# An attention block and a mixture of eight experts on one core: the experts written out instead of a loop

## The chip, the cores and the metric

The kernel runs on one core of a Trainium2 chip. The metric is the device time of one execution in microseconds (us). The names of the engines are those of the profile: PE is the matrix engine (PEld its weight loads), DVE the vector engine, ACT the scalar engine, POOL the general engine, SP the engine that issues most DMA transfers. Each engine runs its own list of instructions; they meet only through semaphores.

## The reference

The input `x` is 16 x 256 x 512 in f32. A gated attention layer against a context of the same shape comes first, then a gated mixture of experts. The expert part, cut to what matters:

```
scores = jax.nn.softmax(xt @ Wr, axis=-1)          # 4096 tokens, 8 experts
G, idx = jax.lax.top_k(scores.T, k)                # k = 1024 tokens for each expert
X_in = xt[idx]
h = jax.nn.gelu(jnp.einsum('ekd,edh->ekh', X_in, W1) + b1[:, None, :], approximate=False)
X_e = jnp.einsum('ekh,ehd->ekd', h, W2) + b2[:, None, :]
contrib = (G[..., None] * X_e).reshape(E * k, D)
out = jnp.zeros((N, D), dtype=x.dtype).at[idx.reshape(-1)].add(contrib)
```

Each expert has a first layer of 512 x 2048 and a second of 2048 x 512, over the 1024 tokens that score highest for it.

## The kernel before, in words

There are three phases: attention over the 16 rows of the batch, the selection of 1024 tokens for each expert, and the experts, from about 940 us to the end. Only the third is touched.

Everything is f32, made from products of two parts: each factor is split into a high part in the matrix engine's format and a low remainder, and three products (high by high, high by low, low by high) are summed. ACT makes the high part (a copy that rounds), DVE the low one (a subtraction).

For an expert `e` the hidden width of 2048 is walked in 8 pairs of blocks (`p`, `PAIRS` is 8). The first layer of a pair is done by seven products instead of eight (`product(e, p, at)`, `at` from 0 to 6, six matmuls of 128 x 512 each, L1714), whose factors are sums of blocks of the weights and of the tokens. Between the products DVE forms sums of the results in the banks (`sum_of`, L1550): product 4 waits for its sum 1, product 5 for its sums 2 and 3, the products 0 to 2 of the next pair for the last sums of this one. Before its sum 1 of pair 0 DVE has to do `w1_sum(e, 1)`, four additions of weights of the next pair (L1491 to L1498). ACT keeps the first product aside and applies the gelu. In experts 0 to 6 DVE also looks for the next expert's tokens (`find_tokens`, in pairs 0 to 3), and PE places them (L1774).

The second layer has 32 steps of 12 matmuls (L1724): the first half of the tokens between the products of the pairs, the second half behind them in 16 rounds `r`, with the last two steps taken together (`layer2_end`). In these rounds the rows of the next expert are transposed (L1688), copied, split and summed. At the end ACT scales the four tiles of `y` by the gates (`y_scale`, L1352), DVE adds the bias (`y_add`, L1558, four at the end of each half), and POOL scatters the rows into the output, after it has gathered those of the next expert. SP loads the weights two blocks ahead, each when DVE has done with the buffer.

The order of the work on each engine is written out by hand in a function `expert(e, last)` that each of the five engines has, and all five hand it to `experts(eng, expert)` (L1178). There the engine runs a loop of its own over experts 0 to 6 (`eng.Fori`), with `e` in a register, and then the code of expert 7 once more behind it, with `last` true. With `e` in a register, each value that a wait compares with (such as `7 * n + 2 + 7` with `n = 8 * e + p`) is worked out by instructions of the engine. The loop has no barrier: the engines jump back each when it gets there. Some code ahead of the loop prepares expert 0.

Of the kernel before, what the change touches and what calls it, by code (L numbers as in the profile page):

```python
# [22 lines left out]
EXPERTS = 8  # L23
# [1082 lines left out]
def expert_phase(nc, a, out, rows_dram, ident, tanh_g, raw1, raw2, w1_in, w2_in, index, b1, numbers, psum, sb_all,  # L1106
# [6 lines left out]
    LAST_E = EXPERTS - 1  # L1113
    with ctx:
# [62 lines left out]

        def experts(eng, expert):  # L1178

            with eng.Fori(0, LAST_E) as e:  # L1180
                expert(e, False)
            expert(LAST_E, True)

        @block.sync
        def _(sp):
            def expert(e, last):
                for p in range(PAIRS):
                    if p + 2 < PAIRS or not last:
                        sp.wait_ge(w1_ready, PAIRS * e + p + 1)
                        sp.sem_inc(passed)  # L1190
                        load_pair(sp, a, raw1, w1_in, e + (p + 2) // PAIRS, (p + 2) % PAIRS)
                    for s in (2 * p, 2 * p + 1):
                        sp.wait_ge(w2_ready, STEPS * e + s + 1)
                        sp.sem_inc(passed)
                        load_rows(sp, a, raw2, w2_in, e, s + 2)
                    if p == 3:
                        sp.wait_ge(y_out, 8 * e + 8)
                        sp.sem_inc(passed)
                        sp.dma_start(b2[:], a["L0_ffn_b2"][e].partition_broadcast(P)).then_inc(b2_in, 16)
                for s in range(HB, STEPS):  # L1200
                    if s + 2 < STEPS or not last:
                        sp.wait_ge(w2_ready, STEPS * e + s + 1)
                        sp.sem_inc(passed)
                        load_rows(sp, a, raw2, w2_in, e + (s + 2) // STEPS, (s + 2) % STEPS)

            experts(sp, expert)

        @block.gpsimd
        def _(pool):
# [33 lines left out]
            def expert(e, last):  # L1243
# [11 lines left out]
                scatter(e, 1)  # L1255

            experts(pool, expert)

        @block.scalar
        def _(act):  # L1260
# [108 lines left out]
            def expert(e, last):  # L1369
# [47 lines left out]
                for t in range(STILES):  # L1417
                    y_scale(e, 1, t)

            experts(act, expert)  # L1420

        @block.vector
# [407 lines left out]
```

## Time and profile before

| what | us |
|---|---|
| median of 3 runs | 2338.19 |
| lowest and highest of the runs | 2335.06, 2341.09 |
| the profiled execution | 2345.22 |
| its span, first to last instruction | 2343.1 |
| PE busy in it | 2195.1 |
| DVE, ACT, POOL busy | 1416.2, 1245.8, 414.3 |

The busy time of PE is nearly the span, and it is counted over matmuls that overlap, so it cannot be set against the speed of the engine at its peak. What the page's row of 40 slices says of the granted clock is 9 tenths or more nearly everywhere, but for the selection phase around 900 us. The idle time of other engines says nothing by itself here: what counts is time in which PE starts no matmul. Times in the timeline are from the start of the span.

### The profile page before, as it was taken

The page shows a single profiled execution, that of the slowest core. Times are in us where ns is not written, and L with a number is a line of the kernel's source. Part 1 is how long each engine was busy: PE and PEld are TensorE (multiplying, and loading weights), DVE is VectorE, ACT ScalarE, POOL GpSimd, SP SyncE. Part 2 cuts the span into 40 slices and gives each one's busy share as a digit, 9 for nine tenths or more (in the row PEclk, how much of TensorE's full clock was granted, in tenths as well). Part 3 has the DMA queues.
Part 4 walks back from the last instruction along what each step waited for, and adds up shares of the span by engine and source line. Part 5 has one row for each costly group of instructions (what it writes and reads, how often), then busy time and mean ns, then how long its engine had stood idle before and what let it go on. Part 6 is the DMA issues. An engine that isn't in the chain of part 4 may idle for free.

```text
span 2343.1 us, 42611 instructions
## 1 busy us (share of the span) xinstructions
PE 2195.1 (94%) x12247; PEld 1894.1 (81%) x12247; DVE 1416.2 (60%) x3437; ACT 1245.8 (53%) x2349; POOL 414.3 (18%) x375
## 2 busy tenths in 40 slices
PE   6999999999999971899999999999999999999997
PEld 5999999999999960688788788788788788788886
DVE  3455545555545537765866866866767757757654
ACT  3566655565556620545555546546546546546543
POOL 2122322222232121002102102102102102102102
PEclk8899999999999965899999999999999999999999
DMA  4344434344333311134324424334334334334314
GB/s 155 90 118 132 122 99 117 110 124 122 111 110 113 99 66 46 52 96 114 87 94 118 96 85 120 92 95 113 92 95 114 87 95 122 78 95 122 95 47 97
DMA packets 147745, 236.28 MB, mean 101 GB/s; under 512 B 21312, under 2 KB 54224, under 8 KB 147536
## 3 DMA queue, kind: packets, MB, share of 16 engines
q1 hardware_dynamic: 132880, 199.50, 29.2%
q0 software_dynamic: 14656, 34.37, 7.7%
q8 instruction: 85, 1.39, 0.2%
q14 instruction: 124, 1.02, 0.1%
HBM read 149.77 MB, written 33.69 MB: 78 GB/s over the span
## 4 chain that ended last, share of the span: by engine, by line
PE 54%; DVE 3%; issue 2%; ACT 0%; DVEq 0%; POOL 0%; ACTq 0%; POOLq 0%
PE bank L1724 28%; PE bank L1714 24%; PE bank L1688 1%; DVE h_second L1550 1%; DVE y L1558 0%; DVE x_lo L1457 0%; PE bank L1774 0%; DVE h_lo L1526 0%; DVE h_first L1550 0%; DVE w_lo L1518 0%; POOL out_x L1233 0%; ACT y L1352 0%; ACT w_hi L1307 0%; DVE column L144 0%; DVE token L149 0%
## 5 line engine op out<-in xcount | busy, mean ns | idle before, releaser
L1724 PE MATMUL bank<-w_hi,h_hi 128*128 128x512 f32 x1024 | 401.9, 392 | 2.5 <-DVE w_lo L1518 2.4
L1724 PE MATMUL bank<-w_hi,h_lo 128*128 128x512 f32 x1024 | 399.0, 390 | 0.0
L1724 PE MATMUL bank<-w_lo,h_hi 128*128 128x512 f32 x1024 | 398.9, 390 | 0.0
L1714 PE MATMUL bank<-x_hi,w_hi 128*128 128x512 f32 x896 | 358.2, 400 | 25.5 <-DVE h_second L1550 15.3
L1714 PE MATMUL bank<-x_hi,w_lo 128*128 128x512 f32 x896 | 350.6, 391 | 0.0
L1714 PE MATMUL bank<-x_lo,w_hi 128*128 128x512 f32 x896 | 350.4, 391 | 0.0
L499 DVE CUSTOM_DVE_ANT_0 E<-bank,mask 128x128 f32<-128x128 f32 (+1 forms) x512 | 162.7, 355 | 241.0 <-PE bank L658 238.8
L473 ACT ACTIVATE ET<-bank 128x384 f32<-128x384 f32 x256 | 124.3, 486 | 217.9 <-PE bank L667 217.5
L1714 PEld LDWEIGHTS bank<-x_hi,w_hi 128*128 128x128 f32 x896 | 169.0, 189 | 75.4 <-DVE h_second L1550 28.1
L1724 PEld LDWEIGHTS bank<-w_hi,h_hi 128*128 128x128 f32 x1024 | 192.4, 188 | 43.9 <-DVE h_lo L1526 3.5
L1724 PEld LDWEIGHTS bank<-w_hi,h_lo 128*128 128x128 f32 x1024 | 192.3, 188 | 40.2
L1724 PEld LDWEIGHTS bank<-w_lo,h_hi 128*128 128x128 f32 x1024 | 192.4, 188 | 38.7
L1714 PEld LDWEIGHTS bank<-x_hi,w_lo 128*128 128x128 f32 x896 | 168.9, 189 | 36.3
L1714 PEld LDWEIGHTS bank<-x_lo,w_hi 128*128 128x128 f32 x896 | 169.3, 189 | 33.0
L1518 DVE TENSOR_TENSOR w_lo<-w_raw,w_hi 128x512 fp32r<-128x512 f32 x256 | 175.5, 686 | 17.1 <-ACT w_hi L1307 16.8
L1214 POOL COPY picks_in<-index 128x4 uint32 (+1 forms) x16 | 5.1, 321 | 935.9 <-DVE index L1583 565.5
L1307 ACT ACTIVATE w_hi<-w_raw 128x512 fp32r<-128x512 f32 x256 | 158.5, 619 | 19.1 <-DMA w_raw<-in_L_ffn_W 18.8
L1233 POOL DMA_INDIRECT out_x<-y,picks_out x64 | 120.2, 1879 | 257.5 <-DVE y L1558 235.7
L1341 ACT ACTIVATE h_second<-h_second,b 128x512 f32<-128x512 f32 x128 | 92.8, 725 | 126.3 <-DVE h_second L1550 126.0
L667 PE MATMUL bank<-ident,E 128*128 128x128 f32 x768 | 136.0, 288 | 15.9 <-ACT E L418 15.8
L1526 DVE TENSOR_TENSOR h_lo<-h_second,h_hi 128x512 fp32r<-128x512 f32 x128 | 88.4, 691 | 100.7 <-ACT h_hi L1318 99.0
L1318 ACT ACTIVATE h_hi<-h_second 128x512 fp32r<-128x512 f32 x128 | 80.9, 632 | 115.9 <-PE bank L1724 101.1
(232 smaller groups left out, 4787.7 us busy)
## 6 DMA issues: line engine op xcount, KB each, us to landing
w_raw<-in_L_ffn_W SPq DMA_DIRECT2D x256, 256.0 KB, 2.7
w_raw<-in_L_ffn_W SPq DMA_DIRECT2D x64, 512.0 KB, 4.1
K_stacked<-KT_hi SPq DMA_DIRECT2D x256, 64.0 KB, 2.2
Q_stacked<-QT_hi SPq DMA_DIRECT2D x256, 64.0 KB, 2.0
token_rows<-rows SPq DMA_DIRECT2D x16, 520.0 KB, 3.2
xin<-in_x SPq DMA_DIRECT2D x16, 512.0 KB, 3.6
cin<-in_ctx SPq DMA_DIRECT2D x16, 512.0 KB, 4.7
K_stacked<-KT_lo SPq DMA_DIRECT2D x128, 64.0 KB, 2.0
```

The lines of the kernel that those rows point to most:

```text
L473: act.activation(ET[n % 2][:], PT[n % 2][:, 0:3 * P], ACT.Copy).then_inc(et_done, 1)
L499: ins = dve.tensor_tensor_reduce(out=E[e][:, lo:hi], in0=S[e][:, lo:hi], in1=mask[:, (1 - t) * P:2 * P], scale=-SCALE, scalar=-MASKED, op0 ...
L667: ins = pe.transpose(PT[n % 2][:, k * P:(k + 1) * P], E[n % 2][:, k * P:(k + 1) * P], ident[:])
L1233: pool.indirect_dma_start(out=out_rows, out_offset=bass.IndirectOffsetOnAxis(ap=picks_out[th][:, t:t + 1], axis=0), in_=y[:, t, :], in_off ...
L1307: act.activation(w2_hi[s % RING][:], raw2[s % 2][:], ACT.Copy).then_inc(w2_hi_done, 1)
L1318: act.activation(h_hi[s % RING][:], src[:] if s < HB else src, ACT.Copy).then_inc(h_hi_done, 1)
L1341: act.activation(tile, tile, ACT.Gelu, bias=b1[:, bass.ds(e, 1), m]).then_inc(h_done, 1)
L1518: dve.tensor_tensor(w2_lo[s % RING][:], raw2[s % 2][:], w2_hi[s % RING][:].bitcast(F32), ALU.subtract).then_inc(w2_ready, 1)
L1526: dve.tensor_tensor(h_lo[s % RING][:], src, h_hi[s % RING][:].bitcast(F32), ALU.subtract).then_inc(h_ready, 1)
L1550: dve.tensor_tensor(to, x, z, op).then_inc(sums, 1)
L1714: ins = pe.matmul(ACC[at][:, :], l[:, k, :], r[:, x, k, :], start=(at in OPEN and i == 0), stop=(i == 5), skip_group_check=True)
L1724: return pe.matmul((R, Q)[th][t][:, :], x[s % RING][:, cols], w[s % RING][:, :], start=(m == 0 and n == 0), stop=(m == HB - 1 and n == 2))
```

## The change

The loop goes. Each engine gets the code of the eight experts one behind the other, with `e` a number of the program that writes the code, so every value of a wait and every address is a constant. The experts' functions are the same. All lines behind L1179 move up by one.

```diff
         def experts(eng, expert):
 
-            with eng.Fori(0, LAST_E) as e:
-                expert(e, False)
-            expert(LAST_E, True)
+            for e in range(EXPERTS):
+                expert(e, e == LAST_E)
```

On PE, the place between two experts: the last matmuls of the second layer (L1724) and the first of the next expert's first layer (L1714). Before, with the entry of the loop and its head first, and its end below:

```order
L1180 UNCONDITIONAL_BRANCH
L1180 ISA
L1699 ISA
L1701 REGISTER_ALU
L1714 MATMUL bank<-x_hi,w_hi 128x512
L1714 MATMUL bank<-x_lo,w_hi 128x512
...
L1724 MATMUL bank<-w_lo,h_hi 128x512
L1724 MATMUL bank<-w_hi,h_lo 128x512
L1180 REGISTER_ALU
L1180 COMPARE_AND_BRANCH
L1714 MATMUL bank<-x_hi,w_hi 128x512
L1714 MATMUL bank<-x_lo,w_hi 128x512
```

From the compare and branch PE goes back to the L1699 of the head six times, and falls through to the matmul below it, expert 7's first, once. After, the same place has nothing in between:

```order
L1723 MATMUL bank<-w_hi,h_hi 128x512
L1723 MATMUL bank<-w_lo,h_hi 128x512
L1723 MATMUL bank<-w_hi,h_lo 128x512
L1713 MATMUL bank<-x_hi,w_hi 128x512
L1713 MATMUL bank<-x_lo,w_hi 128x512
L1713 MATMUL bank<-x_hi,w_lo 128x512
```

Nothing has changed its place among the matmuls; the branch and the register instructions ahead of the products are gone.

On DVE, the same boundary: the last additions to `y` (L1558), the four sums of weights (L1491 to L1498) and sum 1 (L1550, `h_second<-first_product`). Before, head and end of the loop:

```order
L1487 ISA
L1491 TENSOR_TENSOR w_sums<-w_raw 128x256
L1492 TENSOR_TENSOR w_sums<-w_raw 128x256
L1493 ISA
L1495 TENSOR_TENSOR w_sums<-w_sums,w_raw 128x256
L1496 REGISTER_ALU
L1498 TENSOR_TENSOR w_sums<-w_sums,w_raw 128x256
L1534 ISA
L1550 TENSOR_TENSOR h_second<-first_product,bank 128x512
...
L1558 SCALAR_TENSOR_TENSOR y<-b,gate,y 128x512
L1180 REGISTER_ALU
L1180 COMPARE_AND_BRANCH
```

After, in one piece:

```order
L1557 SCALAR_TENSOR_TENSOR y<-b,gate,y 128x512 x4
L1490 TENSOR_TENSOR w_sums<-w_raw 128x256
L1491 TENSOR_TENSOR w_sums<-w_raw 128x256
L1494 TENSOR_TENSOR w_sums<-w_sums,w_raw 128x256
L1497 TENSOR_TENSOR w_sums<-w_sums,w_raw 128x256
L1549 TENSOR_TENSOR h_second<-first_product,bank 128x512
```

The operations keep their order here too; the waits' own instructions are gone with the registers.

## Rows read from the trace of the kernel before

**Rows 1.** The page: span and instructions; busy time of each engine.
```profile
span 2343.1 us, 42611 instructions
...
PE 2195.1 (94%) x12247; PEld 1894.1 (81%) x12247; DVE 1416.2 (60%) x3437; ACT 1245.8 (53%) x2349; POOL 414.3 (18%) x375
```

**Rows 2.** Windows: start:end, length, then busy us by engine, clock, DMA.
```profile
1299.50:1472.80 173.30, 170.16 (x784) 138.46 (x784) 118.96 (x197) 94.54 (x151) 24.96 (x20) 1.00 0.39 100
```

**Rows 3.** Waits of PE from 960 us on: total us, times, longest.
```profile
PE bank L1714 <- DVE h_second L1550: 15.3, 20, 1.0
PE bank L1724 <- DVE w_lo L1518: 2.4, 6, 0.6
PE bank L1714 <- issue: 1.8, 4, 0.6
PE bank L1714 <- ACT y L1352: 1.3, 1, 1.3
```

**Rows 4.** Timeline of PE, boundary into trip 2: start, us, instruction, [idle before <- releaser].
```profile
1298.98 0.39 PE L1724 MATMUL bank<-w_hi,h_lo 128*128 128x512 f32 x1
1299.78 0.49 PE L1714 MATMUL bank<-x_hi,w_hi 128*128 128x512 f32 x1 [0.41 <-issue]
...
1306.12 0.50 PE L1714 MATMUL bank<-x_hi,w_hi 128*128 128x512 f32 x1 [0.61 <-DVE h_second L1550]
...
1308.67 0.51 PE L1714 MATMUL bank<-x_hi,w_hi 128*128 128x512 f32 x1 [0.90 <-DVE h_second L1550]
...
1315.21 0.50 PE L1714 MATMUL bank<-x_hi,w_hi 128*128 128x512 f32 x1 [0.77 <-DVE h_second L1550]
```

**Rows 5.** Timeline of PE, boundaries into trips 1, 3 and 6.
```profile
1126.04 0.39 PE L1724 MATMUL bank<-w_hi,h_lo 128*128 128x512 f32 x1
...
1135.58 0.51 PE L1714 MATMUL bank<-x_hi,w_hi 128*128 128x512 f32 x1 [0.90 <-DVE h_second L1550]
...
1472.35 0.39 PE L1724 MATMUL bank<-w_hi,h_lo 128*128 128x512 f32 x1
1472.85 0.49 PE L1714 MATMUL bank<-x_hi,w_hi 128*128 128x512 f32 x1
...
1991.91 0.39 PE L1724 MATMUL bank<-w_hi,h_lo 128*128 128x512 f32 x1
...
2001.41 0.50 PE L1714 MATMUL bank<-x_hi,w_hi 128*128 128x512 f32 x1 [0.90 <-DVE h_second L1550]
```

**Rows 6.** Timeline of PE, from trip 6 into expert 7.
```profile
2164.76 0.39 PE L1724 MATMUL bank<-w_hi,h_lo 128*128 128x512 f32 x1
2164.99 0.39 PE L1714 MATMUL bank<-x_hi,w_hi 128*128 128x512 f32 x1
...
2172.94 0.47 PE L1714 MATMUL bank<-x_hi,w_hi 128*128 128x512 f32 x1 [0.99 <-DVE h_second L1550]
```

**Rows 7.** Timeline of DVE, boundary into trip 2.
```profile
1299.12 2.73 DVE L1558 SCALAR_TENSOR_TENSOR y<-b,gate,y 128x512 f32<-128x512 f32 x4
1303.80 0.42 DVE L1491 TENSOR_TENSOR w_sums<-w_raw 128x256 f32<-128x256 f32 x1 [1.95 <-issue]
...
1305.38 0.68 DVE L1550 TENSOR_TENSOR h_second<-first_product,bank 128x512 f32<-128x512 f32 x1
```

**Rows 8.** Timeline of DVE, from trip 6 into expert 7.
```profile
2164.87 2.74 DVE L1558 SCALAR_TENSOR_TENSOR y<-b,gate,y 128x512 f32<-128x512 f32 x4
2167.52 0.42 DVE L1491 TENSOR_TENSOR w_sums<-w_raw 128x256 f32<-128x256 f32 x1
...
2169.10 0.68 DVE L1550 TENSOR_TENSOR h_second<-first_product,bank 128x512 f32<-128x512 f32 x1
```

**Rows 9.** DMA queue of code: 1299.5:1472.8, 2166:2343.1, 1300:1301; packets, MB, share.
```profile
q8 instruction: 9, 0.15, 0.3%
...
q8 instruction: 5, 0.08, 0.2%
...
q8 instruction: 1, 0.02, 6.3%
```

## The prediction

> **What bounds the kernel now.** I read the page first, then the stretches by trip, the list of waits, and last the start times around the places where one expert ends and the next begins. The page says that the matrix engine (PE) is busy for 94% of a span of 2343.1 us [rows 1]. The reader is to see there that no other engine can set the pace: whatever the change gives or takes must show as time in which PE starts no matmul. The expert loop makes 7 trips, and from one to the next it takes (1991.91 - 1126.04)/5 = 173.2 us [rows 5]; expert 7 stands behind it as straight code. A stretch of 173.3 us has PE busy for 170.16 us and DVE, the next engine, for 118.96 us, at a granted clock of 1.00 [rows 2]. So about 3 us in a trip are open at all. The waits say what they are: PE stood 15.3 us for DVE's `h_second`, 2.4 us for `w_lo`, 1.8 us for "issue" (nothing that the profile shows) and 1.3 us for `y` [rows 3]. "Issue" is the strange one, so I went to where it falls: the first matmul of a trip.
>
> **What a trip boundary costs.** Matmuls of 512 columns start 0.227 us apart while nothing holds PE (in [rows 6] 2164.99 less 2164.76). At the boundary into trip 2 the last matmul of expert 1 starts at 1298.98 and the first of expert 2 at 1299.78, 0.80 us later; 24 matmuls on, product 4 waits for DVE until 1306.12, and product 5 (the 31st matmul) starts at 1308.67 [rows 4]. That wait for DVE is not of PE's making. DVE ended four `y` additions at about 1301.85 (start 1299.12 and 2.73 us), and then did nothing for 1.95 us, again "issue", until `w_sums` at 1303.80 [rows 7]; the sum that product 4 waits for stands fifth behind that gap. Both engines had their next inputs. What they had in common is a taken jump back to the head of the loop.
>
> The trace has its own control for this. Between trip 6 and expert 7 the compare and branch is executed too, but falls through. There PE goes from 2164.76 to 2164.99 without a pause [rows 6], and DVE, whose `y` additions start at 2164.87 and take 2.74 us, has `w_sums` at 2167.52 without a gap [rows 8]. Product 4 then waits for nothing, and product 5 starts at 2172.94 [rows 6]. This is the order of work that the changed kernel has at all seven boundaries, before `find_tokens`, which only experts 0 to 6 have, comes into DVE's row.
>
> **The change part by part.** (1) *Taken jumps go.* I count from the start of the last matmul of one expert to the start of product 5 of the next, since behind product 5 the two cases run alike. Falling through: 2172.94 - 2164.76 = 8.18 us. Jumping: 1135.58 - 1126.04 = 9.54 at the first boundary, 1308.67 - 1298.98 = 9.69 at the second, 2001.41 - 1991.91 = 9.50 at the sixth [rows 4, 5]. The differences are 1.36, 1.51 and 1.32, a mean of 1.40 us. Seven trips make six jumps back, and I take these three (the first, the second and the last) for all: 6 x 1.40 = 8.4 us. Part of it is PE's own stop, part DVE's, and a little is the slow restart after each.
>
> (2) *Registers go.* By the order of instructions the loop body has 102 register and semaphore instructions of their own on PE, 152 on DVE, 188 on ACT, 22 on POOL and 67 on SP, expert 7 none: all waits are against constants then. About 7 x 531 = 3,700 executed instructions disappear. I cost this at nothing. What hides it is the queue in front of each engine: DVE's five operations up to the sum take 2167.52 to 2169.10 = 1.58 us in expert 7 with no such instruction between them, and behind the gap in the loop 1303.80 to 1305.38 = 1.58 us with three [rows 7, 8]. If that cover were gone somewhere it would be a gain: the nearest bound is PE's 2.4 us for `w_lo` near the end of the trips [rows 3], whose chain runs through SP, ACT and DVE.
>
> (3) *The wait behind product 5 stays.* Product 5 itself needs two sums from DVE in a row (0.90 us idle in the loop, 0.99 us in expert 7 [rows 4, 6]), and in experts 0 to 6 `find_tokens` makes DVE late for the second pair (0.77 us at 1315.21 [rows 4]). DVE has the same work there and starts it relative to PE as before, so I take 0 for both. This is what is late next, once the jump no longer is.
>
> **The sum.** 2345.22 us is the profiled execution's own time (2343.1 of span and 2.1 around it). 2345.22 - 8.4 = 2336.8 us. The median of the three runs is 2338.19, 7.0 us under the profiled one, and nothing in the difference hangs on the profiler, so the forecast for runs is 2338.19 - 8.4 = 2329.8, rounded 2330 us: 0.36% faster. What a measurement of this kernel can tell from no change is about 0.3%, 7.0 us, so the forecast lies just outside.
>
> **The rivals.** *The stop of DVE stays, or something takes its place.* If DVE's 1.95 us came not from the jump but from work that the profile doesn't show, PE would only lose its own stop and wait longer at product 4; the end of the chain, product 5, would not move. Gain 0 to 1.6 us (six times PE's smallest stop, 1472.35 to 1472.85 less 0.227 = 0.27 [rows 5]), 2337 us. For it: product 4 waits for DVE at the second boundary. Against it: [rows 8] has the same operations and no gap. "Advanced Engine Details and Errata" of the Trainium skill, section "Control Flow Timing", speaks for this end of it: a compare and branch takes some 108 ns, so that seven of them would be worth an estimated 0.8 us. The trace does not bear it out for a jump that is taken, whose gap is 1.95 us on DVE [rows 7], and does for one that falls through, which shows none [rows 8].
>
> *Code doesn't come fast enough (slower).* In straight code each engine runs over the edge of a piece every 25 us or so. If PE had to stand for the transfer, at 1.0 us a piece [rows 9], 7 experts with about 6 pieces each would cost 42 us, less the 8.4: 2338 + 34 = 2372 us. It decides from one visible piece in five on (8.4 us). Against it: expert 7 has 5 such pieces, and PE's only idle row near its start is the one for DVE; the waits list has 1.8 us of "issue" in four cases, all at the jumps [rows 3].
>
> *More than the boundary.* SP's copies start a little sooner after DVE's word without their register work, and the wait for `w_lo` goes: 8.4 + 2.4 = 10.8 us, 2327 us. If the second pair in (3) also came earlier, by up to 7 x 0.77 = 5.4 us, 2322 us. For it: those chains pass four engines. Against it: the equal 1.58 us in (2).
>
> *The change doesn't do what it says:* excluded, since the order has no branch and no register instruction left in the experts.
>
> **How the numbers follow.** Forecast 0.68, stop stays or moves 0.16, code too slow 0.06, more than the boundary 0.10. The three medians spread over 6 us, and the gain of the forecast lies between 7 and 10 us, so I give it 0.78 to come out beyond 0.3%: faster 0.68 x 0.78 + 0.10 = 0.63. Within 0.3%: 0.15 + 0.16 = 0.31. Slower 0.06. The range takes the whole of the forecast, the larger gain of the third rival and most of the first: 2323 to 2338 us.
>
> **What would show it.** Right: no "issue" row on PE or DVE at any expert's start; a period of 173.2 - 1.4 = 171.8 us from expert to expert; product 4 without a wait and product 5 waiting about 1.0 us in all eight; PE busy within 2 us of before; pieces of code about a quarter fewer. Wrong: PE rows with "issue" within an expert (code too slow); a period of 173; or a wait at product 5 that has grown by what product 0 and 4 lost. A gain beyond 10 us would say that (2) is not free.

## The result, and the profile after

The kernel with the experts written out takes 2326.45 us (median of 9 runs, 2319.13 to 2333.20) against 2336.84 us for the kernel before in the same rounds (9 runs, 2330.39 to 2342.06). The ratio is 0.9959 with a 95% interval of 0.9939 to 0.9978: faster by 0.41%, or 9.6 us (5.1 to 14.3). The ratio is taken over all runs; the two medians are 10.4 us apart. The forecast was 8.4 us.

The page of the kernel after: span and instructions, busy time of each engine, and the two queues that bring code.

```profile
span 2324.7 us, 38693 instructions
...
PE 2180.0 (94%) x12247; PEld 1885.5 (81%) x12247; DVE 1416.1 (61%) x3437; ACT 1246.9 (54%) x2349; POOL 428.6 (18%) x375
...
q8 instruction: 69, 1.13, 0.2%
q14 instruction: 91, 0.75, 0.1%
```

The engines execute the same operations as in [rows 1]; 3,918 instructions are gone (42,611 - 38,693), all of them of the sequencers. The code queues move 160 pieces where the page of before has 85 and 124, 209 in all.

The timeline of PE after, at the boundary into expert 2, answers [rows 4] (lines are one lower, since the file is a line shorter):

```profile
1289.31 0.39 PE L1723 MATMUL bank<-w_hi,h_lo 128*128 128x512 f32 x1
1289.54 0.39 PE L1713 MATMUL bank<-x_hi,w_hi 128*128 128x512 f32 x1
...
1297.49 0.47 PE L1713 MATMUL bank<-x_hi,w_hi 128*128 128x512 f32 x1 [0.99 <-DVE h_second L1549]
...
1304.11 0.50 PE L1713 MATMUL bank<-x_hi,w_hi 128*128 128x512 f32 x1 [0.92 <-DVE h_second L1549]
```

The first product follows 0.23 us behind the last matmul, product 4 has no row with idle time, and product 5 starts 8.18 us behind the last matmul. All seven boundaries read 8.17 or 8.18 us; before, the six with a jump read 9.49 to 9.71, a mean of 9.60. DVE at the same place, for [rows 7]:

```profile
1289.46 2.73 DVE L1557 SCALAR_TENSOR_TENSOR y<-b,gate,y 128x512 f32<-128x512 f32 x4
1292.11 0.42 DVE L1490 TENSOR_TENSOR w_sums<-w_raw 128x256 f32<-128x256 f32 x1
...
1293.69 0.68 DVE L1549 TENSOR_TENSOR h_second<-first_product,bank 128x512 f32<-128x512 f32 x1
```

The gap of 1.95 us ahead of `w_sums` is gone. What is left of PE's waits in the experts, for [rows 3]:

```profile
PE bank L1713 <- DVE h_second L1549: 13.2, 14, 1.0
PE bank L1723 <- DVE w_lo L1517: 2.8, 5, 1.1
```

Fourteen waits for `h_second` instead of 20, and nothing on "issue" or `y`.

**Where the 18.4 us between the two traces are.** The spans are further apart (2343.1 and 2324.7) than the medians. From product 5 of expert 0 to product 5 of expert 7 it takes 2172.94 - 962.27 = 1210.67 us before and 2155.07 - 953.37 = 1201.70 after: 9.0 us, at the place of the change. The end differs by 0.5 us. The other 8.9 us lie ahead of that, in code that is the same in both: the first product of expert 0 starts at 944.2 us before and at 935.2 after. Windows of two stretches of the attention phase, before (busy us of PE, PEld, DVE, ACT, POOL with counts; then granted clock, DMA share, GB/s):

```profile
130.00:430.00 300.00, 295.05 (x2211) 279.50 (x2210) 154.19 (x606) 178.13 (x420) 80.47 (x72) 0.97 0.41 117
430.00:730.00 300.00, 295.03 (x2191) 279.70 (x2190) 152.24 (x598) 176.96 (x417) 80.42 (x72) 0.95 0.40 112
```

and after:

```profile
130.00:430.00 300.00, 294.81 (x2247) 279.45 (x2247) 157.76 (x622) 181.67 (x429) 83.58 (x75) 0.99 0.43 119
430.00:730.00 300.00, 294.96 (x2192) 279.65 (x2191) 152.71 (x602) 176.75 (x417) 78.47 (x71) 0.95 0.41 115
```

PE is busy for the same 295 us, but gets 2211 matmuls done in the first stretch before and 2247 after, at a granted clock of 0.97 and 0.99. A difference of two single traces would have credited the change with twice what it does. Whether the clock differs by chance is taken up in the last experiments.

### The profile page after: what moved, and what is told of

Same layout as the page of the kernel before. It is cut to its first block, busy times and chain, and to the rows that moved or that the text cites. A ratio compares the mean times of both kernels' runs of the same rounds, so it can differ in the third digit from the quotient of the medians.

```text
span 2324.7 us, 38693 instructions
## 1 busy us (share of the span) xinstructions
PE 2180.0 (94%) x12247; PEld 1885.5 (81%) x12247; DVE 1416.1 (61%) x3437; ACT 1246.9 (54%) x2349; POOL 428.6 (18%) x375
## 4 chain that ended last, share of the span: by engine, by line
PE 54%; DVE 2%; issue 1%; ACT 1%; DMA 0%; POOL 0%; DVEq 0%; ACTq 0%; SPq 0%; POOLq 0%
PE bank L1723 28%; PE bank L1713 25%; PE bank L1687 1%; DVE h_second L1549 0%; DMA w_raw<-in_L_ffn_W 0%; DVE h_lo L1525 0%; DVE w_lo L1517 0%; DVE xs L1478 0%; ACT h_hi L1317 0%; PE bank L1773 0%; DVE h_first L1549 0%; ACT h_first L1340 0%; POOL out_x L1232 0%; DVE slot L1571 0%; DVE w_lo L1510 0%
## 5 line engine op out<-in xcount | busy, mean ns | idle before, releaser
L1232 POOL DMA_INDIRECT out_x<-y,picks_out x64 | 132.4, 2069 | 258.8 <-DVE y L1557 237.4
L1213 POOL COPY picks_in<-index 128x4 uint32<-128x4 uint32 x16 | 5.6, 352 | 911.5 <-DVE index L1582 541.4
```

Of the source, the lines that this page charges most:

```text
L1232: pool.indirect_dma_start(out=out_rows, out_offset=bass.IndirectOffsetOnAxis(ap=picks_out[th][:, t:t + 1], axis=0), in_=y[:, t, :], in_off ...
```

## The experiments

All runs are variants of the two kernels; what is compared is read from their traces at the boundaries, where a reading of the same kernel repeats to 0.2 us, and not from single times, which differ by 10 us. "Stretch" is the time from the start of the last matmul of an expert to the start of product 5 of the next; "period" the mean time from expert to expert between the first and the last boundary.

**One engine loops, the others are written out.** The edit, with PE as the example:

```diff
+            if eng is nc.tensor:
+                with eng.Fori(0, LAST_E) as e:
+                    expert(e, False)
+                expert(LAST_E, True)
+            else:
                 for e in range(EXPERTS):
                     expert(e, e == LAST_E)
```

> Only PE keeps the loop, the four other engines have the experts written out. Theory A (each engine pays for its own taken jump, and the two stops partly lie over each other): PE stops 0.3 to 1.4 us at its first matmul of a trip, DVE has no gap, product 4 has no wait; from the last matmul of an expert to product 5 of the next about 8.18 + 0.7 + 0.1 = 9.0 us, a period of 172.4 us. Rival B (the cost lies in DVE's jump alone): 8.2 us and 171.6, as in the kernel written out. Rival C (the register instructions cost, spread over the expert): the period is longer, but the stretch at the boundary is 8.2 us.

> Only DVE keeps the loop. Theory A: DVE stands 1.7 to 2.0 us before w_sums, PE has no stop at its first matmul, and product 4 waits for DVE for about 1.9 - 0.6 = 1.3 us (0.6 us is what DVE had to spare where the loop falls through); last matmul to product 5 about 9.5 us, a period of 172.9 us. The prices of this run and of the one with PE's loop add up to about 2.1 us where both together cost 1.5: they are not to be added. Rival B (DVE's jump alone): 9.7 us, the whole price. Rival C (registers): no gap before w_sums, a longer period.

> Only ACT keeps the loop. Theory A: ACT stands some 2 us between its last y and first_product, of which 0.7 us it would have waited for PE anyway; sum 1 needs first_product, so product 4 may come 0 to 0.7 us late: 8.2 to 8.9 us, a period of 171.6 to 172.3 us. Rival C (register instructions cost, spread): ACT has the most of them (188 in a trip), so this would be the slowest of the four runs with one loop.

> Only SP and POOL keep the loop. Theory A: nobody waits for them at the boundary, so 8.2 us and a period of 171.6 us as written out, and the scatter's end as before. Rival D (copies issued with registers come later and delay w_lo): waits of PE for w_lo grow by up to 1 us in a trip.

| who loops | stretch, mean of six | period |
|---|---|---|
| nobody (the kernel after) | 8.18 | 171.6 |
| PE | 9.00 | 172.5 |
| DVE | 9.68 | 173.3 |
| ACT | 8.19 | 171.8 |
| SP and POOL | 8.18 | 172.0 |
| all (the kernel before) | 9.60 | 173.1 |

With PE alone, its timeline has the stop at the first product and nothing at product 4:

```profile
1283.09 0.39 PE L1728 MATMUL bank<-w_hi,h_lo 128*128 128x512 f32 x1
1284.09 0.49 PE L1718 MATMUL bank<-x_hi,w_hi 128*128 128x512 f32 x1 [0.61 <-issue]
...
1292.10 0.50 PE L1718 MATMUL bank<-x_hi,w_hi 128*128 128x512 f32 x1 [0.90 <-DVE h_second L1554]
```

With DVE alone, DVE has the gap, and PE stands at product 4 for longer than with all engines looping, since it has not been held up itself:

```profile
1302.08 0.44 DVE L1495 TENSOR_TENSOR w_sums<-w_raw 128x256 f32<-128x256 f32 x1 [1.76 <-issue]
...
1304.51 0.47 PE L1718 MATMUL bank<-x_hi,w_hi 128*128 128x512 f32 x1 [1.21 <-DVE h_second L1554]
1307.12 0.47 PE L1718 MATMUL bank<-x_hi,w_hi 128*128 128x512 f32 x1 [0.99 <-DVE h_second L1554]
```

Theory A said 9.0 and 9.5 us for the two and got 9.00 and 9.68; rival B (DVE's jump alone) said 8.2 and 9.7, so it has the second and misses the first. The prices are 0.82 and 1.50 us, and 1.42 where all engines jump: DVE's jump alone costs all that the six boundaries cost, and PE's own stop lies within it. (That 1.50 is more than 1.42 is product 5's wait, 0.99 us idle where PE's code is written out and 0.90 where it loops.) With ACT looping, ACT stands for 2.06 us at the same place, where it stands 0.67 us in the kernel after, but its `first_product` comes early enough:

```profile
1287.52 0.60 ACT L1329 ACTIVATE first_product<-bank 128x512 f32<-128x512 f32 x1 [2.06 <-PE bank L1718]
```

The row names a bank as what ended ACT's wait, not "issue", so a jump can hide behind another name. Rival C (register instructions spread over the expert) expected the longest period with ACT, which has the most of them (188 in a trip). Its period is 171.8 us, and 171.6 in a second execution, against 172.5 with PE and 173.3 with DVE. Rival D cannot be refused by one run: with SP and POOL looping PE waits 5.1 us for `w_lo`, against 2.8 in the kernel after and 3.9 with ACT looping, and the period is 0.4 us longer. These waits come out differently in each execution of a kernel (2.8 and 1.1 in the two of the kernel after), so this is at most a hint.

**Registers without a jump.** Two experts in a trip:

```diff
-            with eng.Fori(0, LAST_E) as e:
+            with eng.Fori(0, LAST_E - 1, 2) as e:
                 expert(e, False)
+                expert(e + 1, False)
+            expert(LAST_E - 1, False)
             expert(LAST_E, True)
```

> All engines loop over experts 0 to 5 with two experts in a trip (three trips, two jumps back, into experts 2 and 4), and experts 6 and 7 are straight behind it. Inside a trip e still lies in a register: the boundaries into experts 1, 3 and 5 have register instructions and no jump. Theory A (jumps): stretch from the last matmul to product 5 of 8.2 us at the boundaries into 1, 3, 5, 6 and 7, and 9.6 us into 2 and 4; with registers alone nothing. Rival C (register instructions, or e in a register at all): into 1, 3 and 5 it stays near 9.6 us, or the periods without a jump stay over 172 us.

The stretches are, from the first boundary on, 8.09, 9.68, 8.08, 9.99, 8.08, 8.18 and 8.18 us. DVE inside a trip (into expert 1) and across a jump (into expert 2) in this one trace:

```profile
1121.54 2.73 DVE L1560 SCALAR_TENSOR_TENSOR y<-b,gate,y 128x512 f32<-128x512 f32 x4
1124.19 0.42 DVE L1493 TENSOR_TENSOR w_sums<-w_raw 128x256 f32<-128x256 f32 x1
...
1292.90 2.73 DVE L1560 SCALAR_TENSOR_TENSOR y<-b,gate,y 128x512 f32<-128x512 f32 x4
1297.55 0.43 DVE L1493 TENSOR_TENSOR w_sums<-w_raw 128x256 f32<-128x256 f32 x1 [1.92 <-issue]
```

So it is the jump and not the register. With registers the stretch is even 0.09 us shorter. PE passes both jumps without a stop, and the stretches are 9.68 and 9.99 all the same: DVE's gap is 1.92 us at the first and 2.25 at the second. Within the trip, PE waits once for 1.85 us for `w_lo` ahead of the jump into expert 4, longer than the 1.1 us that it waits at most in the kernel after; one trace doesn't say why. At the second jump product 3 also waits 0.66 us for ACT's `first_product`, so ACT's jump is not always early enough.

**A jump over one instruction.** In the written-out kernel, between two experts, on every engine:

```diff
             for e in range(EXPERTS):
                 expert(e, e == LAST_E)
+                if e < LAST_E:
+                    with eng.Fori(0, 2):
+                        eng.sem_inc(turned_back)
```

> The experts are written out, and between two of them each engine runs a loop of two trips around one increment of an own semaphore, so it takes one jump back over a single instruction. Theory A2 (the price of a taken jump is the fetch of code that is no longer at hand): the near jump costs little, below 0.4 us on DVE, which had 0.6 us to spare, so the stretch stays at 8.2 to 8.4 us and the period at 171.6. Rival E (any taken jump empties what the engine has read ahead and costs 1.7 to 2 us): 9.6 us and 173.1, as with the loop over the experts.

All stretches are 8.17 or 8.18 us, the period is 171.7, and DVE's next sum stands without a gap:

```profile
1284.25 2.73 DVE L1561 SCALAR_TENSOR_TENSOR y<-b,gate,y 128x512 f32<-128x512 f32 x4
1286.90 0.42 DVE L1494 TENSOR_TENSOR w_sums<-w_raw 128x256 f32<-128x256 f32 x1
```

The additions ahead of it run for 2.7 us while the sequencer can already be busy with the loop, so this bounds the near jump only from above. Hence the same with 41 trips, on DVE alone (`if e < LAST_E and eng is nc.vector`, `Fori(0, 41)`):

> The experts written out, and on DVE alone, between two experts, a loop of 41 trips around one increment of a semaphore: 40 jumps back over one instruction. The four additions to y ahead of it (2.7 us) can hide at most 2.7 us of it, which left open what the two-trip loop cost. Theory A2 (only code that is no longer at hand costs): 0.05 to 0.2 us a trip, so DVE stands 0 to 5.5 us before w_sums. Rival E (any taken jump costs 1.7 us or more): 65 us or more at each of the seven places.

```profile
1299.80 2.74 DVE L1561 SCALAR_TENSOR_TENSOR y<-b,gate,y 128x512 f32<-128x512 f32 x4
1315.91 0.42 DVE L1494 TENSOR_TENSOR w_sums<-w_raw 128x256 f32<-128x256 f32 x1 [13.37 <-issue]
```

DVE stands 13.37 us at each of the seven places. A trip (increment, counter, jump) takes between 13.37/41 = 0.33 us, if nothing was hidden, and (13.37 + 2.74)/41 = 0.39 us. I had expected 0.05 to 0.2, which was too low; the rival's 1.7 us a jump falls all the same. In the two executions of the kernel before, the jump back over an expert's code leaves 1.73 to 1.99 us standing behind the same additions, where two near trips leave nothing. What differs is how far back the target lies.

The queues of code show what comes of that. In the kernel in which DVE alone loops, the last matmul ahead of expert 2 starts at 1297.47 us, and DVE passes its compare and branch 1.46 us later, while its additions still run. The code queue q14 then moves one piece of 8 KB, from 1299.94 to 1300.32, and `w_sums` starts at 1302.08. The first line below is the code queue of this kernel from 1299.9 to 1300.4 us; the second is all its queues from 2164 to 2168 us, where the branch into expert 7 falls through:

```profile
q14 instruction: 1, 0.01, 4.8%
...
DMA packets 0, 0.00 MB, mean 0 GB/s; under 512 B 0, under 2 KB 0, under 8 KB 0
```

At all six jumps such a piece starts 2.46 to 2.50 us behind the last matmul, and `w_sums` starts 1.65 to 1.78 us behind its landing; in the kernel with the near jumps no piece moves between the last matmul and DVE's sums at six of the seven boundaries. From the branch to the next instruction of DVE's list it takes 2.77 to 2.94 us, of which the additions hide 1.4. So a far jump waits for its code, but the transfer of 0.4 to 0.5 us is the smaller part of it; what the time behind the landing goes to stays open.

The same reading explains PE. Its piece comes on q8, and in the 19 cases in which PE stops at a jump (PE alone looping, the two executions of the kernel before, and one in the kernel of the next experiment) its first product starts 1.66 to 1.92 us behind the landing: PE stands longer where the piece lands later.

**The other loop of the kernel.** The attention phase has a loop over the rows of the batch. Written out in the kernel before:

```diff
-            for i in range(-1, STEADY[0]):
-                step(i, i % 2, i // 2)
-            first = STEADY[0]
-            turns = (STEADY[1] - ahead - first) // 2
-            with eng.Fori(0, turns) as j:
-                for k in range(2):
-                    step(2 * j + (first + k), (first + k) % 2, j + (first + k) // 2)
-            for i in range(first + 2 * turns, LAST + 1):
+            for i in range(-1, LAST + 1):
                 step(i, i % 2, i // 2)
```

> The kernel before, with the loop over the rows of the batch in the attention phase written out instead (PE and ACT take five jumps back in it, DVE, POOL and SP four), and the loop over the experts kept. In the trace of the kernel written out PE waits 1.9 to 2.1 us for ACT's E at four places of that loop, where DVE stands 2.4 us before masked scores. Theory A: these waits go, 8 us or 0.35% of 2337; the granted clock falls behind each of them, and if it no longer does, up to 10 us more. Rival F (the attention loop's jumps are hidden, as ACT's jump between experts is): within 0.3% of before.

2311.07 us (4 runs) against 2333.92 (11 runs), ratio 0.9915 (0.9885 to 0.9946), or 19.8 us. Rival F (within 0.3%) falls. The two medians are 22.9 us apart. The kernel after still has the jumps; at one of four such places, which cost 1.94 to 2.11 us each, PE waits 2.11 us:

```profile
603.00 0.55 PE L667 MATMUL bank<-ident,E 128*128 128x128 f32 x3 [2.11 <-ACT E L418]
```

Windows of the same trace around two of these stops (at 397 and at 603 us) and in the middle of a trip (441 us):

```profile
396.00:404.00 8.00, 6.94 (x35) 6.94 (x36) 3.78 (x16) 5.08 (x12) 0.00 (x0) 0.57 0.34 83
441.00:448.00 7.00, 7.00 (x27) 6.07 (x27) 2.55 (x14) 1.39 (x4) 0.98 (x2) 0.51 0.00 0
604.00:609.00 5.00, 4.93 (x31) 4.83 (x31) 3.25 (x14) 3.56 (x10) 0.00 (x0) 0.66 0.38 92
```

Behind the two stops most of the time is at the lower of the two levels of PE's clock (1.2 of 2.4 GHz), and so it is at 441 us, where PE had not stood. The expectation that it falls behind each of the four stops missed: behind the first, from 299 to 305 us, the granted clock is 1.00. PE's waits for this `E` from 100 to 800 us, in the kernel before and with the loop written out:

```profile
PE bank L667 <- ACT E L418: 10.0, 13, 2.1
...
PE bank L660 <- ACT E L411: 3.0, 14, 0.7
```

and the windows:

```profile
130.00:430.00 300.00, 299.09 (x2308) 283.68 (x2308) 159.93 (x632) 185.52 (x437) 89.39 (x82) 1.00 0.44 121
430.00:730.00 300.00, 298.93 (x2311) 283.51 (x2310) 159.85 (x635) 186.34 (x440) 84.89 (x75) 1.00 0.44 120
```

The longest wait is 0.7 us, the clock is 1.00, and PE starts 4619 matmuls in these 600 us where it started 4402 before. The four stops are 8 us. For the rest there is the clock: 0.03 and 0.05 less of it over 300 us each, as in the kernel before, is an estimated 24 us of matmuls if all of the time were bound by PE. Together that is about what the two traces differ by, in which the first product of expert 0 moves from 944.2 to 909.8 us, but it is more than the 20 to 23 us of the runs. The granted clock over whole runs, 0.958 to 0.964 in the eleven and 0.964 to 0.969 in the four, a mean difference of 0.006, is an estimated 14 us, and with the stops 22. That the stops cause the lower clock is argued from where it lies; the stretch at 441 us and the stop at 299 us speak against it as the whole account. In this kernel PE's stop at the experts' jumps is zero at five of six boundaries and 2.14 us at one, though PE loops as before, and the stretches are still 9.42 to 9.53 at the five: once more DVE's jump suffices. No piece moves on q8 in the 9 us ahead of the five, and one lands 1.92 us ahead of the first product at the sixth.

**Both loops written out.**

> Both loops written out, the one over the rows of the batch and the one over the experts. Theory A: the gains add, since they lie in different phases: 9.0 for the experts and 8 to 18 for attention, 17 to 27 us, a ratio of 0.9885 to 0.993 to the kernel before. Rival G (so much straight code is no longer fetched in time): PE has idle time that no engine explains within a row or an expert, and the gain is below that of either change alone.

2308.93 us (6 runs) against 2333.92 (11 runs), ratio 0.9878 (0.9855 to 0.9900), 28.5 us (the two medians are 25.0 apart): just beyond the 27 us of theory A by the ratio, within it by the medians. The two ratios multiply to 0.9959 x 0.9915 = 0.9874, which agrees with gains that add. The runs alone don't separate this kernel from the one with only attention written out, since the intervals overlap. The traces do, for the experts: from their first product to the end it takes 1389.9 us here and 1397.5 there. PE's row of code is three times as long as before. PE has one row on "issue" at the experts, 0.61 us at the first product of expert 0, ahead of a wait of 7.8 us for `x_lo`, and none from there on: rival G falls.

**The same code again.**

> The changed kernel once more, to see what two executions of the same code differ by. Theory H (the first 8.9 us of the 18.4 that the two traces are apart come from the granted clock in the attention phase, which differs from one execution to the next): the first product of expert 0 starts anywhere from 929 to 944 us, as in the runs with this attention code so far, and from there on the stretches at the boundaries are 8.18 us and the period 171.6 us to 0.4. Rival I (the change itself made the attention phase faster): the first product starts at 935 us to 1 us.

> The kernel before once more. Its first trace had the first product of expert 0 at 944.2 us, the two of the changed kernel at 935.2 and 933.7, with the same code up to there. Theory H (scatter between executions): anywhere from 929 to 944 us. Rival J (the code of the experts somehow sets how the attention phase runs, so that each kernel has its own value): 944 us to 1.5 us. In the experts: stretches at the six jumps of 9.4 to 9.8 us, a period of 173.2.

> The kernel in which ACT alone loops, once more; its first trace had the first product at 930.8 us. Theory H: anywhere from 929 to 944 us. Rival J (each kernel has its own value): 930.8 us to 1.5 us. In the experts: stretches of 8.2 us as in the first run of it.

| kernel | first product of expert 0, us |
|---|---|
| before, and again | 944.2, 941.4 |
| DVE loops | 943.1 |
| SP and POOL loop | 940.0 |
| two experts in a trip | 939.8 |
| after, and again | 935.2, 933.7 |
| ACT loops, and again | 930.8, 934.5 |
| near jump, 41 near jumps | 931.0, 931.6 |
| PE loops | 929.2 |

The code up to there is the same in all. Two executions of one kernel differ by 1.5 to 3.7 us, so rival J in its strict form falls, and so does rival I with its 1 us. But theory H expected any value for any kernel, and the values fall into two groups, 939.8 to 944.2 where DVE or SP and POOL loop later on, and 929.2 to 935.2 elsewhere. One more pair on record has one attention code in two kernels, the written-out one: the first product starts at 909.8 us where all engines loop over the experts, and at 917.1 where none does. There the loops go with the earlier start. What the traces do differ by is the granted clock: from 130 to 430 and from 430 to 730 us it is 0.97 and 0.95 before, 0.97 and 0.97 before again, 0.99 and 0.95 after, 0.98 and 0.96 after again, and 0.99 and 0.97 with PE looping, which is the earliest. So scatter of the clock is the likelier reading, but three pairs are too few to call it settled. The timed runs bound it: of 9.6 us the experts account for 9.0 and the end for up to 0.5, and the interval (5.1 to 14.3) leaves some 5 us either way for the rest. In the experts the three repeats confirm the first traces: six jumps at 9.51 to 9.75 us before, 8.17 or 8.18 after, and 8.18 to 8.22 with ACT looping.

## Why the prediction was right, and where its steps missed

- *What a boundary costs.* The fall-through into expert 7 was the right control. It had 8.18 us, and all seven boundaries have it now. The price by three pairs, 1.40 us each, is 1.42 by all six.
- *The sum.* 8.4 us forecast; in the trace 8.5 us at the boundaries and 9.0 from product 5 of expert 0 to that of expert 7 (a period of 171.6 where 171.8 was forecast); 9.6 us in the runs. 2326.45 us lies in the range; the 2330 was 3.6 us too high, of which 1.35 are the kernel before, which had 2336.84 us this time and not 2338.19. With an interval of 5.1 to 14.3 us the runs can't tell 8.4 from 9.6; what bears the forecast out is the price at the boundaries. The 9.0 us of the trace come close to it partly by luck, since terms that the sum had at 0 offset each other: 8.5 at the boundaries, 0.8 lost in the wait for the second pair, 0.5 lost at `w_lo` (0.4 by the list of waits), and 1.8 won at places that the prediction doesn't have. Of these, 0.6 us are spread thin. The other 1.2 us are one place in each of experts 0 to 6, where from the last matmul of a step of the second layer to the third one behind it 0.85 us pass before and 0.68 after. Here it is in expert 1, before and then after:

```profile
1178.80 0.39 PE L1724 MATMUL bank<-w_hi,h_lo 128*128 128x512 f32 x1
1179.08 0.49 PE L1714 MATMUL bank<-x_hi,w_hi 128*128 128x512 f32 x1
1179.41 0.39 PE L1714 MATMUL bank<-x_lo,w_hi 128*128 128x512 f32 x1
1179.64 0.40 PE L1714 MATMUL bank<-x_hi,w_lo 128*128 128x512 f32 x1
...
1168.46 0.39 PE L1723 MATMUL bank<-w_hi,h_lo 128*128 128x512 f32 x1
1168.69 0.39 PE L1713 MATMUL bank<-x_hi,w_hi 128*128 128x512 f32 x1
1168.92 0.39 PE L1713 MATMUL bank<-x_lo,w_hi 128*128 128x512 f32 x1
1169.14 0.39 PE L1713 MATMUL bank<-x_hi,w_lo 128*128 128x512 f32 x1
```

  It is there in both executions of the kernel before and with DVE alone looping, and in neither of the kernel after, nor with PE or ACT looping, nor with only attention written out. Its cause stays open.
- *"Part of it is PE's own stop, part DVE's."* This reading missed. DVE's jump alone gives 9.68 us, the whole price. PE's stop is paid while DVE stands, and adds nothing to it.
- *Registers cost nothing.* Nearly, with the sign turned round. PE starts product 5 0.99 us idle with a constant in its wait, and 0.90 with a register (1.15 and 1.06 us late against a steady pace), and which of the two it is goes with PE's own code in all runs. So the change costs 0.09 us at product 5 of each of experts 0 to 6. At the six jumps this is already in the 1.40, since the control, expert 7, has constants. The instructions that went are 3,918, where the prediction counted 3,700.
- *The waits behind product 5 stay.* The wait for the second pair rose from 0.77 to between 0.90 and 0.94 in experts 1 to 6, which is 0.8 us that the sum had at 0. The wait for `w_lo` rose from 2.4 to 2.8 us, within what two executions differ by (1.1 in the second).
- *Straight code is fetched in time.* 160 pieces and no stop of PE on "issue" in the experts. A near trip takes 0.33 to 0.39 us, and the near jumps had no piece of code beside them at six of seven boundaries; a far jump on DVE takes 2.77 to 2.94 us from the branch and moves a piece. By "Instruction fetch mechanics" (the Trainium skill, "Runtime: NRT & Kernel Launch"), code is brought ahead in sequence, and a taken branch to a target that is not at hand waits for a DMA. The traces agree with both halves.
- *The flat price of a branch,* the rival's estimated 0.8 us in all, is refuted for the far jump. For the near one, a whole trip with its increment and counter takes three to four times the 108 ns of "Control Flow Timing" (the Trainium skill, "Advanced Engine Details and Errata"), which doesn't contradict it.
- *"Nothing in the difference hangs on the profiler"* held, but a single pair of traces would have said 18.4 us.
- *"PE busy within 2 us of before"* missed: it fell from 2195.1 to 2180.0 us. From 960 to 2170 us, in the experts, it did not fall (1189.82 and 1194.33, the second with more matmuls in the window); the fall lies ahead of them, where the granted clock differs too.

## What to carry to other kernels

A loop on an engine costs where its jump back stands on the path, and that can be one engine's jump: look for the engine that stands ahead of its first operation of a trip for longer than at the fall-through, under whatever name, and ask who waits for that operation. Before removing a loop, compare a trip's boundary with a fall-through in the same trace, since that prices the change without a run. A loop with the granted clock below 1.00 around its stops is the one to try first: here the one that was left alone had 8 us of stops and was worth 20, twice the one that was written out. That is one case.

## What the runs showed of the hardware that I had not expected

- A jump back over an expert's code left DVE standing for 1.67 to 2.25 us in all 26 cases of five traces, of which 25 lie below 2.0. In the two executions of the kernel before it left PE standing for 0.27 to 1.44 us (the largest is put down to ACT's `y`, but it follows the landing of a piece like the others); in another kernel with the same loop PE stood for 0 at five and 2.14 us at one. Where PE stood, it went on 1.66 to 1.92 us behind the landing of a piece of code.
- A near trip on DVE takes 0.33 to 0.39 us, more than I had put on it.
- Without the jumps in the attention phase the granted clock from 130 to 730 us is 1.00 in one kernel and 0.99 and 1.00 in the other, and with them 0.95 to 0.99, lower also at places that follow no stop.
